# Half of the input's transposes moved from TensorE to VectorE in a conditioned residual kernel

## What was changed

Tiles 2, 3, 5 and 7 of x no longer go through TensorE. They are loaded in another layout, in four transfers of 32 partitions each, whose pieces are 64 features (256 bytes) of one token; VectorE then transposes a whole tile in 32x32 squares with one instruction, straight into `hT`. The features come out in another order (feature 2k+c is row k of chunk c), and the weights are loaded or read in that order. The linear weight and the affine weight are loaded and transposed the same way. Tile 0's four blocks are issued on two queues, and its down product and sum run half by half as the halves arrive; its sum, and those of tiles 3 and 6, are made by TensorE from both chunks of `hT` instead of from GpSimd's pairing. The order of the work is rewritten on every engine; part of the demodulation and clipping moves between VectorE and ScalarE; tile 4's offset scale moves to GpSimd; the last tile is stored in two transfers instead of four.

```diff
+    SQUARED = (2, 3, 5, 7)
+    THROUGH_PE = tuple(t for t in range(TILES) if t not in SQUARED)
+    PAIRED = (1, 2, 4, 5, 7)
+    OFFSET_ON_DVE = ()
+    MULTIPLIED = ((4, 6), (1, 5, 6))
-    DEMOD_ON_DVE = (1, 3, 4, 5, 6)
-    OFFSET_ON_DVE = (4,)
+    x_squares = rows.rearrange("(t f r) (q e) -> t q r f e", r=SQ, q=Q, f=F)
...
+        def load_square(eng, t, q):
+            eng.dma_start(x_in[q * SQ:(q + 1) * SQ, t].rearrange("p (f e) -> p f e", f=F),
+                          x_squares[t][q]).then_inc(x_loaded[t], 16)
...
         def _(sp):
-            for j in range(TJ):
-                sp.dma_start(x_nat[:, 0, j], x_tiles[0][:, j]).then_inc(x_block[j], 16)
-            sp.dma_start(dp_sb[:], ...).then_inc(dp_in, 16)
-            sp.dma_start(x_nat[:, 1], x_tiles[1]).then_inc(x_loaded[1], 16)
+            for j in range(0, TJ, 2):
+                sp.dma_start(x_in[:, 0, j * D:(j + 1) * D], x_tiles[0][:, j]).then_inc(x_block[j], 16)
+            sp.dma_start(dp_sb[:], ...).then_inc(dp_in, 16)
+            sp.dma_start(dgb_sb[:, 0], down_gamma).then_inc(dgb_in, 16)
+            sp.dma_start(dgb_sb[:, 1], down_beta).then_inc(dgb_in, 16)
+            load(1)
...
+            load(2)
...
+            for q in range(Q):
+                sp.dma_start(aff_sq[q * SQ:(q + 1) * SQ]..., affine_w.rearrange("(f r) (q s) -> q r f s", ...)[q])
+            for q in range(Q):
+                sp.dma_start(w_sq[q * SQ:(q + 1) * SQ]..., weight.rearrange("(f r) (q e) -> q r f e", ...)[q])
+            for t in range(3, TILES):
+                load(t)
...
         def _(act):
+            for j in range(1, TJ, 2):
+                act.dma_start(x_in[:, 0, j * D:(j + 1) * D], x_tiles[0][:, j]).then_inc(x_block[j], 16)
...
         def _(dve):
+            def transpose_x(t):
+                dve.wait_ge(x_loaded[t], 16 * Q)
+                dve.transpose(hT[:, t].rearrange("p c t -> p (c t)"),
+                              x_in[:, t].rearrange("p (f s c) -> p c f s", c=DC, s=SQ)).then_inc(xT_squared, 1)
+            def transpose_affine():
+                dve.wait_ge(aff_in, 16 * Q)
+                dve.transpose(affT[:], aff_sq[:]).then_inc(affT_sb, 1)
+            def transpose_weight():
+                dve.wait_ge(w_in, 16 * Q)
+                dve.transpose(wT[:].rearrange("p c o -> p (c o)"),
+                              w_sq[:].rearrange("p (f s c) -> p c f s", c=DC, s=SQ)).then_inc(wT_sb, 1)
...
             down_tables()
             scale_down(0)
             sum_down(0)
+            transpose_x(2)
+            relu_low(0)
+            transpose_affine()
+            scale_down(1)
             up_tables()
-            relu_low(0)
-            scale_down(1)
             sum_down(1)
             scale_up(0)
+            transpose_weight()
+            add_up(0)
             relu_low(1)
-            add_up(0)
+            transpose_x(3)
             scale_down(2)
...
         def _(pool):
-            pair_x(0)
             pair_x(1)
             pair_x(2)
             offset_scale(0)
-            pair_x(3)
             offset_add(0)
             pair_x(4)
...
         def _(pe):
+            def warm_up(products):
+                for _ in range(products):
+                    pe.matmul(ps_up[:, 1], ones_r[:, 0:P], ones_r[:], start=True, stop=True)
...
             def down_sum(t):
+                if t in PAIRED:
...
+                else:
+                    for c in range(DC):
+                        for half in range(2):
+                            last = pe.matmul(down_bank(t)[half * H:(half + 1) * H, 1], ones[:],
+                                             hT[:, t, c, halves(half)], start=(c == 0), stop=(c == DC - 1))
...
             transpose_first(0)
+            transpose_cond()
+            warm_up(2)
             transpose_first(1)
-            down_project(0)
+            warm_up(1)
+            down_first(0)
+            down_first(1)
             down_tables()
-            transpose_in(1, 0)
-            down_sum(0)
-            transpose_affine()
-            up_tables()
+            warm_up(1)
+            transpose_in(1)
             down_project(1)
             down_sum(1)
-            transpose_in(2, 0)
+            up_tables()
             up(0)
-            transpose_in(3, 0)
+            styles()
             down_project(2)
             down_sum(2)
-            transpose_weight()
-            styles()
+            transpose_in(4)
             up(1)
...
-            transpose_in(4, 0)
             norms()
-            transpose_in(5, 0)
             down_project(3)
             down_sum(3)
+            transpose_in(6)
             up(2)
```

More of the change, by code:

```diff
@@ L124, in bass_cond_resid @@
         y_ps = [sem(f"y_ps{c}") for c in range(DC)]
-        y_scaled = sem("y_scaled")
+        y_scaled = [sem(f"y_scaled{c}") for c in range(DC)]
         y_clipped = [sem(f"y_clipped{c}") for c in range(DC)]
+        last_clipped = [sem(f"last_clipped{c}") for c in range(DC)]
         z_ready = [sem(f"z_ready{c}") for c in range(DC)]
@@ L254, in evacuate_sum, with clip_low, end_demodulate, end_clip_low @@
                 wait(act, off_scaled, len(copied) - 1)
-                act.activation(act_sum[:, len(copied) % 2], ps_sum[:], ACT.Copy).then_inc(act_sum_ready, 1)
+                act.activation(act_sum[:, len(copied) % 2], sum_bank(t), ACT.Copy).then_inc(act_sum_ready, 1)
             def demodulate(t, c):
                 act.wait_ge(y_ps[c], t + 1)
+                if t < 2:
+                    act.wait_ge(newton, 4)
                 for b in range(TB):
                     tokens = y_bank(t, c)[:, b * S:(b + 1) * S]
-                    last = act.activation(tokens, tokens, ACT.Relu, bias=vec_cols[:, DC + c:DC + c + 1],
+                    last = act.activation(tokens, tokens, ACT.Relu, bias=vec_cols[:, 1, c:c + 1],
                                           scale=demod[:, c, t * TB + b:t * TB + b + 1])
-                last.then_inc(y_clipped[c], 1)
+                last.then_inc(clipped(t, c)[0], 1)
+            def clip_low(t, c):
+                act.wait_ge(y_scaled[c], MULTIPLIED[c].index(t) + 1)
+                act.activation(y_bank(t, c), y_bank(t, c), ACT.Relu,
+                               bias=vec_cols[:, 1, c:c + 1]).then_inc(clipped(t, c)[0], 1)
+            def end_demodulate(part, o):
+                k = part * DC + o
+                act.wait_ge(end_y_ps[k], 1)
+                for b in range(HB):
+                    tokens = end_bank(part, o)[:, b * S:(b + 1) * S]
+                    first = LAST * TB + part * HB
+                    last = act.activation(tokens, tokens, ACT.Relu, bias=vec_cols[:, 1, o:o + 1],
+                                          scale=demod[:, o, first + b:first + b + 1])
+                last.then_inc(end_clipped[k], 1)
+            def end_clip_low(part, o):
+                k = part * DC + o
+                act.wait_ge(end_scaled[k], 1)
+                act.activation(end_bank(part, o), end_bank(part, o), ACT.Relu,
+                               bias=vec_cols[:, 1, o:o + 1]).then_inc(end_clipped[k], 1)
             def evacuate_out(t):
@@ L278, in evacuate_end @@
                                bias=shift[:, 1:2], scale=2.0).then_inc(end_out[part * DC + o], 1)
             def evacuate_affine():
[L281 to L285, removed]
+                act.wait_ge(vec_in, 32)
@@ L287, in styles @@
+                act.activation(vec_cols[:, 0], vec_raw[:, 0], ACT.Copy, scale=2.0).then_inc(vec_ready, 1)
+                act.activation(vec_cols[:, 1], vec_raw[:, 1], ACT.Identity, bias=shift[:, 0:1],
+                               scale=0.5).then_inc(vec_ready, 1)
             def styles(table, func, done):
-                act.wait_ge(affT_sb, 3)
+                act.wait_ge(vec_ready, 2)
                 act.wait_ge(style_ps, 1)
                 for c in range(DC):
-                    last = act.activation(table[:, c], ps_y[:, 1, c * B:(c + 1) * B], func,
-                                          bias=vec_cols[:, c:c + 1], scale=2.0 * GAIN)
+                    last = act.activation(table[:, c], style_psum[:, c * B:(c + 1) * B], func,
+                                          bias=vec_cols[:, 0, c:c + 1], scale=2.0 * GAIN)
@@ L573, in _, with rest_of_up @@
                                pattern=[[-1, P]], channel_multiplier=1).then_inc(ident_ready, 1)
+            def rest_of_up():
+                pool.wait_ge(up_hi_ready, 1)
+                pool.tensor_tensor(up_lo[:], up_sb[:], up_hi[:].bitcast(F32), ALU.subtract).then_inc(up_lo_ready, 1)
             def pair_x(t):
-                pool.wait_ge(xT_sb, t + 1)
-                if t == 0:
-                    pool.wait_ge(first_xT_sb, 1)
-                wait(pool, down_ps, t - 1)
-                pool.tensor_tensor(x_pair[:, t % 2], hT[:, t, 0], hT[:, t, 1], ALU.add).then_inc(x_paired, 1)
+                wait_x(pool, t)
+                before = [n for n in PAIRED if n < t]
+                if len(before) > 1:
```

(120 more changed lines are left out.)

413 lines of the change are left out of this document (199 added, 214 removed).

## What the kernel has to compute

```python
# layer 0: per-batch gains and offsets on a down (256->64) and an up (64->256) projection
dg, db = cond @ down_gamma, cond @ down_beta          # (64, 64)
ug, ub = cond @ up_gamma, cond @ up_beta              # (64, 256)
down = einsum('bsd,bdh->bsh', x, down_project * dg[:, None] + db[:, None])
up   = einsum('bsh,bhd->bsd', relu(down), up_project * ug[:, None] + ub[:, None])
x = x + (up + x)
# layer 1: modulated linear layer with demodulation
styles = cond @ (affine_w / sqrt(128)).T + affine_b   # (64, 256)
dcoefs = rsqrt(sum((weight * styles[:, None]) ** 2, axis=2) + 1e-8)
y = einsum('blc,oc->blo', x * styles[:, None], weight) * dcoefs[:, None]
x = x + clip(y + bias, -256, 256)
```

## The kernel as it stood

| | before |
|---|---|
| time, median of 3 runs | 83.64 us (82.78, 83.64, 83.94) |
| span of the profiled execution, first to last instruction | 81.6 us |
| TensorE busy (matmuls) | 74.9 us, 92%, 388 instructions |
| VectorE busy | 60.0 us, 74%, 104 |
| ScalarE busy | 53.9 us, 66%, 131 |
| GpSimd busy | 58.9 us, 72%, 41 |
| DMA | 10,734 packets, 9.42 MB |
| share of the chain that ended last | PE 86%, DMA 4%, ACT 3%, DVE 2% |

### One profiled run, no edit

One profiled execution on the slowest core, in us unless ns is written; L12 is line 12 of the kernel. 1 busy time (PEld: TensorE's weight loads), 2 busy tenths in 40 slices (PEclk: granted clock), 3 DMA queues, 4 the chain that ended last, 5 costly groups with the idle time before them and its releaser, 6 DMA issues.

```text
span 81.6 us, 1252 instructions
## 1 busy us (share of the span) xinstructions
PE 74.9 (92%) x388; PEld 47.2 (58%) x388; DVE 60.0 (74%) x104; ACT 53.9 (66%) x131; POOL 58.9 (72%) x41
## 2 busy tenths in 40 slices
PE   5977999999889999999999999999999999999820
PEld 5634848766776644843664366647538455587700
DVE  1000117869799969899979969998999989988830
ACT  0372256295978279992956999479979496098740
POOL 3006314069989999999999999999799999991000
PEclk9999999999999999999999999999999999999995
DMA  0889899994000000000000000715160430701895
GB/s 19 245 235 298 255 276 365 352 346 135 8 0 0 0 0 4 0 0 8 4 0 0 0 0 0 257 65 192 48 209 0 158 112 0 257 1 48 274 306 144
DMA packets 10734, 9.42 MB, mean 115 GB/s; under 512 B 1060, under 2 KB 10728, under 8 KB 10728
## 3 DMA queue, kind: packets, MB, share of 16 engines
q1 hardware_dynamic: 10352, 9.24, 35.9%
q10 hardware_dynamic: 376, 0.10, 0.5%
HBM read 5.15 MB, written 4.19 MB: 115 GB/s over the span
## 4 chain that ended last, share of the span: by engine, by line
PE 86%; DMA 4%; ACT 3%; DVE 2%; issue 1%; SPq 1%
PE ps_y L743 25%; PE ps_down L711 10%; PE ps_io L686 10%; PE ps_io L697 8%; PE ps_up L731 6%; PE ps_down L718 5%; PE ps_up L732 5%; DMA x_nat<-in_x_dram 4%; PE ps_sum L733 2%; PE ps_y L754 2%; PE ps_up L754 2%; PE ps_sum L743 2%; PE ps_down L743 2%; PE ps_io L673 1%; PE ps_y L787 1%; ACT hT L242 1%
## 5 line engine op out<-in xcount | busy, mean ns | idle before, releaser
L261 ACT ACTIVATE ps_y<-ps_y,vec_cols,demod 128x64 f32<-128x64 f32 x64 | 19.5, 401 | 4.9 <-PE ps_y L743 4.9
L743 PE MATMUL ps_y<-xm,wT 128*128 128x512 f32 x48 | 21.7, 592 | 0.0
L580 POOL TENSOR_TENSOR x_pair<-hT 128x512 f32<-128x512 f32 x8 | 10.2, 1276 | 10.9 <-ACT hT L242 5.7
L595 POOL TENSOR_TENSOR hT<-hT,off_sc 128x1024 f32<-128x1024 f32 x7 | 16.6, 2366 | 0.2
L743 PEld LDWEIGHTS ps_y<-xm,wT 128*128 128x128 f32 x48 | 9.0, 189 | 8.7 <-issue 8.1
L601 POOL TENSOR_TENSOR xm<-hT,style 128x1024 f32<-128x1024 f32 x7 | 13.3, 1905 | 0.3
L586 POOL TENSOR_TENSOR off_sc<-act_sum,up_tab 128x1024 f32<-128x1024 f32 x6 | 11.4, 1905 | 0.6 <-ACT act_sum L255 0.5
L392 DVE TENSOR_TENSOR ps_up<-ps_up,up_tab 128x1024 f32<-128x1024 f32 x8 | 9.8, 1228 | 1.7 <-PE ps_sum L733 1.5
L242 ACT ACTIVATE hT<-ps_io 128x1024 f32<-128x1024 f32 x7 | 7.2, 1030 | 4.1 <-PE ps_io L686 4.1
L405 DVE TENSOR_TENSOR hT<-ps_up,hT 128x1024 f32<-128x1024 f32 x8 | 9.8, 1221 | 0.2
L270 ACT ACTIVATE out_nat<-ps_io,shift 128x1024 f32<-128x1024 f32 (+1 forms) x9 | 8.2, 934 | 2.2 <-PE ps_io L697 1.9
(11 more groups left out here) (105 smaller groups left out, 112.4 us busy)
## 6 DMA issues: line engine op xcount, KB each, us to landing
x_nat<-in_x_dram SPq DMA_DIRECT2D x7, 512.0 KB, 8.3
out_dram<-out_nat SPq DMA_DIRECT2D x5, 512.0 KB, 2.9
out_dram<-out_nat SPq DMA_DIRECT2D x4, 256.0 KB, 2.3
x_nat<-in_x_dram SPq DMA_DIRECT2D x4, 128.0 KB, 2.6
out_dram<-out_nat SPq DMA_DIRECT2D x4, 128.0 KB, 2.4
w_sb<-in_L_cond_weight_dram SPq DMA_DIRECT2D x1, 256.0 KB, 4.9
up_sb<-n_L_cond_up_project_dram SPq DMA_DIRECT2D x2, 64.0 KB, 4.5
aff_sb<-in_L_cond_affine_w_dram SPq DMA_DIRECT2D x1, 128.0 KB, 4.5
```

The source lines that it names most:

```text
L261: last = act.activation(tokens, tokens, ACT.Relu, bias=vec_cols[:, DC + c:DC + c + 1], scale=demod[:, c, t * TB + b:t * TB + b + 1])
L580: pool.tensor_tensor(x_pair[:, t % 2], hT[:, t, 0], hT[:, t, 1], ALU.add).then_inc(x_paired, 1)
L595: pool.tensor_tensor(hT[:, t], hT[:, t], off_sc[:, t % 2], ALU.add).then_inc(x2_ready, 1)
L743: last = pe.matmul(y_bank(t, o), wT[:, c, o * P:(o + 1) * P], xm[:, t % 3, c], start=(c == 0), stop=(c == DC - 1))
```

## Timing with the edit

The edit cost 3.2% of the run time.

The changed kernel took 85.09 us, the median of four runs (84.37 to 85.46), against 83.21 us (81.65 to 83.94) before, 1.9 us more. Over the fast runs alone, which leave out those more than 1.5% above the fastest of their kernel, the ratio is 1.032, with a 95% interval of 1.018 to 1.045. The change made the kernel slower. The profiled executions differ by 2.1 us: a span of 83.7 us against 81.6.

A forecast was written before the change was run, and what follows sets the result against it. The prediction took no single engine as the bound: TensorE full, GpSimd beside it without a gap. A start 2.9 us sooner, 0.6 us less GpSimd work and about 0.4 in the tail: 83.64 - 3.9 = 79.7 us, range 77.0 to 83.0.

The forecast's parts named there:

- It should begin near 15.4 us, 2.9 us sooner: In the front: with tile 2 transposed on VectorE and tile 0 scaled earlier, GpSimd's first offset scale starts 2.9 us sooner.
- GpSimd runs beside it without a gap: In the middle: beside a full TensorE, GpSimd has 55.4 us of almost pure work, from 18.27 to 73.65 us.
- Most of TensorE's 4 us comes off the path: In the middle: TensorE's saving mostly does not count, since GpSimd's stretch hardly shrinks, by only 0.6 us.
- the end, expected 0.4 us shorter: In the tail, behind GpSimd's stretch: about 0.4 us of the forecast gain of 3.9 us.
- It is nearly full too, but this is absorbed: On VectorE: four transposes at 1.2 us and 0.9 us of weights, less dropped work, add about 1 us without cost.
- The rival of slow small packets: In the loads: 256-byte packets at 45 ns shift tile 3 by 13 us, about 6 reaching the end; slower had 0.12.

## Review

### Why the prediction was wrong

**The main cause.** The front of the kernel became 2.0 us longer instead of 2.9 us shorter, and everything behind it takes the same time. In the profiled executions the linear layer's first product starts at 29.89 us instead of 27.89, and from there to the end it is 53.8 us against 53.7. The front is longer because tile 0's products and tables end 3.35 us later (12.30 against 8.95 us), while the stretch from there to the linear layer is only 1.35 us shorter: TensorE has 3.2 us less to do in it, but waits 1.9 us more, above all for tile 1's copy and pairing, which nothing on TensorE covers any longer. About 1.2 of the 3.35 us come ahead of tile 0's products, which start at 7.78 instead of 6.60: the second half of its transposes ends at 7.42 instead of 5.93, behind a wait for the conditions (now third in ScalarE's queue, 5.06) and warm-up products of 1.15 us. The other 2.2 are the products themselves: one half of the tokens at a time leaves half of TensorE's columns idle, and the product and the sum now both stand ahead of tile 1's transposes, which start at 12.57 instead of 8.88. Put back into pairs, the products took 2.2 instead of about 4.1 us, in part because TensorE became twice as fast sooner in that execution, and the time did not fall; with tile 1's transposes ahead of them as well, the median fell by 0.85 us, to 84.24, and the best execution reached the linear layer at 27.61. So trial shows about half of the 1.9 us; the wait for the conditions and the new waits of TensorE are read from the traces.

**What stays open.** The remaining microsecond could not be put down to one thing. Taking the four warm-up products away gave nothing (86.16 us), loading tile 4 earlier 0.2 (84.86), taking the front's four transposes off VectorE 0.5 (84.59); the runs of each lie further apart than that. Each time the next limit stood right behind: tile 4's load, VectorE, or TensorE at half speed. The end of the half speed moved by more than the differences that were looked for: in four executions with tile 1's transposes ahead of paired products, in the same order, the tables ended at 11.40, 12.30, 12.31 and 13.80 us.

**"It should begin near 15.4 us, 2.9 us sooner"**, of GpSimd's first offset scale: this is the step that failed. The prediction laid its start at 18.27 us to the pairing of tile 2 ahead of it, which waited for that tile's copy. But another wait ended just as late: the scale reads ScalarE's copy of the sum over tile 0's hidden values (`act_sum`), which ended at 18.12 us in the kernel before (first line) and at 19.76 after (second).

```profile
17.52 0.60 ACT L255 ACTIVATE act_sum<-ps_sum 128x512 f32<-128x512 f32 x1
```
```profile
19.16 0.60 ACT L313 ACTIVATE act_sum<-ps_d 128x512 f32<-128x512 f32 x1 [3.04 <-PE ps_d L873]
```

The sum left TensorE at 16.95 us, so without any wait for copies or pairings the scale could have come some 0.6 us sooner (an estimate: 16.95, the copy's 0.60, and the 0.15 from its end to the scale). All else had to come from TensorE, and its new order ahead of the scale was not added up: up of tile 0, which ends with this sum, stands behind tile 0's products, warm-ups, and tile 1's transposes, copy, pairing and sums. The scale began at 19.83 us, 1.56 us later than before.

**"GpSimd runs beside it without a gap"**, taken for what binds the middle, was wrong too. Taking three pairings, 3.8 us, off GpSimd there and giving TensorE 1.3 us of sums for them made the rest of the kernel 1.3 us longer (55.1 instead of 53.8; 86.22 us in all). TensorE binds from the first linear product on; GpSimd was merely paced by it. A full row of nines on two engines does not say which one sets the other.

**"Most of TensorE's 4 us comes off the path"** let TensorE's saving count for nothing, since GpSimd's stretch hardly shrinks. That came out, but for another reason. Behind the linear start two tiles' transposes (2.05 us by the chain) are gone and TensorE's stretch is only 1.0 us shorter: tile 6's sum over both chunks came back (0.43 us), and two pairs of linear products behind a product into 64 columns take 1.92 instead of 1.72 us. But the end, expected 0.4 us shorter, is 1.1 us longer: ScalarE, with more of the last tiles' clipping and a whole output copy behind the last linear product, works without a gap from 77.63 to 80.78 us, and the last store is 256 KB instead of 128. This was read from the traces, not tried.

**"It is nearly full too, but this is absorbed"**, of VectorE's transposes: not in the front, where VectorE is busy 9.8 of 10 us between 20 and 30 us. TensorE stands idle for 0.53 us ahead of up of tile 1, which begins at 23.10 us and whose input VectorE finishes at 23.00. With tile 1's transposes first and tile 4 loaded earlier (84.28 us), VectorE's transposes of tile 2 and of the weights stand on the chain itself. Their size, estimated at 1.2 us, was right: 1.24.

**The rival of slow small packets** (86 us, if a packet of 256 bytes took 45 ns like a large one) comes near the measured time only by chance, and was rightly held unlikely: 7,584 more packets raised the queue's share from 35.9 to 37.8% only, and a packet took 28 ns on average there instead of 45. What the prediction missed is that squares need four transfers a tile and a weight, and each issue holds the queue's engine about 0.45 us: 28 issues stand ahead of tile 4 instead of 14, and its load was issued at 15.28 us. With a quicker front TensorE then waited 1.1 to 2.5 us for it.

### What to carry to other kernels

Moving work off the engine that binds is worth only what the chain gives back at the stretch where it was; here the front, where all engines wait for one tile, lost 3.35 us up to the tables, and the shorter work behind them won back only 1.35. Before putting products by halves or "fillers" ahead of the next tile, add up the in-order queue of the engine up to the instruction that releases the next stage. And mark two or three instructions on the binding engine and compare the stretches between them: a constant rest (53.7, 53.8) tells where not to look first, though two changes can cancel in it, as here (-1.0 and +1.1).

### What the runs showed of the hardware

The time at which TensorE's instructions became twice as fast was not fixed: with the same order of instructions, the eight transposes of tile 1 and the sixteen products behind them took 1.36 and 1.78 us in one execution and 1.9 and 3.47 in another, and the front moved by 2 us with it. The granted clock stands at 1.00, the upper of the two levels (2.4 GHz), in every stretch of both executions from 4 to 14 us, so the column does not show this; only the durations do. TensorE was busy in both from about 5 us to 14 us, with gaps of at most 0.5 us. The Trainium skill's "TensorE: Matmul & The Clock Gate", Part 1, says that the number of slow products at the start varies from run to run; the traces agree.

A fall of the clock does show in that column. With tile 0's products in pairs and nothing else changed, TensorE did nothing from 19.47 to 21.94 us, waiting for a load; the granted clock was 1.00 before, 0.50 from 23.0 to 25.6 us, that is the lower level (1.2 GHz), and 1.00 again from 26 us. Instructions of 512 columns came 0.43 us apart instead of 0.23, and the work behind the wait took about 1.5 us more than in another execution with a shorter one (4.7 against 3.2 us).

Two float32 instructions of 256 columns into different halves of the output partitions take 0.44 us together at the slow speed, as long as one alone.

After a product into 64 columns, the next four instructions of the linear layer take 1.92 us on the chain instead of 1.72.
